# Maxima of the context scores by block diagonal keys, joint groups of maxima, and their split on GpSimd

**Profile.** How to read it: one execution, slowest core, us unless ns; L and a number is a source line. 1 busy time by engine, 2 the same in 40 slices (tenths; PEclk the granted TensorE clock), 3 DMA queues, 4 the chain that set the end, 5 groups by cost and what they waited for, 6 DMA issues and landing times.

```text
span 135.9 us, 2662 instructions; the slowest of 8 cores (133.9 to 135.9 us)
## 1 busy us (share of the span) xinstructions
PE 123.8 (91%) x1002; PEld 102.8 (76%) x1002; DVE 85.7 (63%) x273; ACT 61.6 (45%) x138; POOL 44.9 (33%) x69
## 2 busy tenths in 40 slices
PE   6747999899999789999999998899999999999990
PEld 6636988478899666667879997799787659888680
DVE  2523557355445999773574999763287485669872
ACT  4214365839467348783445814557511662050100
POOL 8600560002999900000280002426000999340000
PEclk9999999999999999999999999999999999999999
DMA  3899999720000039200000000000000000000002
GB/s 110 139 263 325 309 374 296 281 107 2 0 0 0 0 135 381 109 5 0 0 0 5 0 0 0 2 7 0 0 0 0 5 0 0 0 5 0 0 0 77
DMA packets 3920, 9.98 MB, mean 73 GB/s; under 512 B 1247, under 2 KB 2244, under 8 KB 3268
## 3 DMA queue, kind: packets, MB, share of 16 engines
q1 hardware_dynamic: 3764, 9.80, 22.6%
q10 hardware_dynamic: 144, 0.02, 0.1%
HBM read 9.55 MB, written 0.26 MB: 72 GB/s over the span
## 4 chain that ended last, share of the span: by engine, by line
PE 61%; DVE 22%; DMA 6%; issue 3%; ACT 3%; POOL 2%; SPq 1%; DVEq 0%; POOLq 0%
PE ring L1154 13%; PE ring L1144 8%; DMA w<-in_weights 6%; PE obank L1165 5%; PE ring L1253 4%; DVE mxv L902 4%; PE ring L1248 4%; PE ring L1311 4%; PE ring L1281 3%; PE ring L1319 3%; PE ring L1342 2%; DVE stats L787 2%; PE ring L1365 2%; DVE X L1112 2%; PE ring L1193 2%
## 5 line engine op out<-in xcount | busy, mean ns | idle before, releaser
L1144 PE MATMUL ring<-busy 128*128 128x256 f32 x164 | 27.6, 310 | 1.8 <-POOL busy L480 1.1
L1144 PEld LDWEIGHTS ring<-busy 128*128 128x128 f32 x164 | 23.0, 204 | 3.5 <-issue 1.2
L663 ACT ACTIVATE probs<-ring 77x512 f32<-77x512 f32 (+1 forms) x32 | 16.9, 595 | 6.6 <-PE ring L1319 6.3
L507 POOL TENSOR_TENSOR rstd<-mv,half_neg 128x1 f32<-128x1 f32 x6 | 3.3, 553 | 35.4 <-DVE mv L792 35.4
L522 POOL TENSOR_TENSOR w_lo<-w,w_hi 128x512 fp32r<-128x512 f32 x8 | 10.2, 1305 | 10.9 <-DVE mpad L920 10.9
L618 ACT ACTIVATE q_hi<-ring,col 128x256 fp32r<-128x256 f32 (+1 forms) x12 | 5.1, 426 | 13.3 <-PE ring L1154 13.0
L874 DVE SCALAR_TENSOR_TENSOR q_lo<-ring,col,q_hi 128x256 fp32r<-128x256 f32 (+1 forms) x12 | 4.9, 419 | 9.6 <-ACT q_hi L618 9.5
L902 DVE TENSOR_REDUCE mxv<-ring 128x2 f32<-128x512 f32 x16 | 9.9, 683 | 1.7 <-PE ring L1284 1.7
L551 POOL TENSOR_TENSOR w_lo<-w,w_hi 128x512 fp32r<-128x512 f32 x8 | 9.9, 1275 | 0.0
L899 DVE TENSOR_REDUCE mxv<-ring 128x4 f32<-128x308 f32 x16 | 6.8, 471 | 4.3 <-PE ring L1281 4.2
L1248 PE MATMUL ring<-q_hi,sel 128*128 128x256 f32 (+1 forms) x48 | 9.4, 292 | 0.0
(11 more groups left out here) (209 smaller groups left out, 284.0 us busy)
## 6 DMA issues: line engine op xcount, KB each, us to landing
w<-in_weights SPq DMA_DIRECT2D x4, 1024.0 KB, 12.1
w<-in_weights SPq DMA_DIRECT2D x6, 256.0 KB, 9.4
w<-in_weights SPq DMA_DIRECT2D x2, 768.0 KB, 12.1
row<-in_rows SPq DMA_DIRECT2D x1, 1408.0 KB, 10.7
X<-in_x SPq DMA_DIRECT2D x1, 256.0 KB, 3.7
w_raw<-in_w_t SPq DMA_DIRECT2D x1, 256.0 KB
out<-X SPq DMA_DIRECT2D x2, 128.0 KB, 1.7
ctx_raw<-in_ctx SPq DMA_DIRECT2D x1, 77.0 KB
```

Of the source, the lines that this page charges most:

```text
L663: a_.activation(probs[s][0:np_, 2 * (gb % 2) + row_half(s, ph[3]), :], b[0:np_, :], ACT.Exp, scale=QSCALE).then_inc(c.counted("act_read", ...
L1144: mm(b[:, 0:2 * P], busy[:, 0:P], busy[:, :], start=True, stop=True)
```

**Timings so far.**

| what | value |
|---|---|
| time, median of 3 runs (range) | 136.44 us (136.36 to 136.48) |
| the profiled execution, its span on the slowest core | 137.83 us, 135.9 us |
| spans of the cores | 133.9 to 135.9 us |
| busy: PE, DVE, ACT, POOL | 123.8, 85.7, 61.6, 44.9 us |
| chain that ended last: PE, DVE, DMA, ACT, POOL | 61%, 22%, 6%, 3%, 2% |
| granted TensorE clock, slowest core | 1.0 |
| one reduction of maxima (L899 context, L902 own keys) | 471 ns, 683 ns |
| the two operations of negmax, two streams (L916, L920) | 0.29 us, 0.30 us |
| one GpSimd operation on 128x1 (L507) | 553 ns |
| one split of 512 weight columns on GpSimd (L522) | 1305 ns |

**Task.**

```python
x = x + L0_xattn(layernorm(x), ctx)   # cross attention, self attention, GELU feed-forward, each with residual and norm
x = x + L0_ffn(layernorm(x))          # FP8-quantized linear layer
x = x + L1_xattn(layernorm(x), ctx, mask)   # masked cross attention
x = x + L1_ffn(x)                     # 8 experts, the best 2 weighted

def attention(q_in, kv_in, mask):     # 256 queries, D = 256, 16 heads of 16; 77 context keys, or 256 of its own
    q, k, v = heads(q_in @ qw + qb), heads(kv_in @ kw + kb), heads(kv_in @ vw + vb)
    scores = q @ k.T / 4 + mask
    probs = softmax(scores)           # exp(s - max) / sum
    return merge(probs @ v)
```

**Patch.** For the context attentions the keys are copied into Kd, a tile with two heads' keys in a block diagonal: the rows of one head half hold their keys in one block of 78 columns and zeros in the other. One product of all 128 rows then gives the scores of two heads, and a phase "mx" has four products instead of eight. The maxima of both streams lie in one tile mxv, in four groups per attention. "negmax" is gone; a phase "split" on GpSimd copies the maxima of a group rounded and subtracts, and the sign has moved into sel_max. "mt" multiplies the padded group by a rounded identity, for both streams at once, into obank[1] instead of the ring. In the context attentions two groups go together. The projection of the values goes into obank[0] instead of the ring in attentions 0 and 1. The order of phases, KEEP_UP, some places of copies and of weight splits change with it; gelu_hi shares Ks.

```diff
-             1: [("k", a), ("q", a), ("ks", a, 0), ("qs", a, 0), ("ks", a, 1), ("mx", a, 0), ("mx", a, 1), ("qs", a, 1)],
+             1: [("k", a), ("q", a), ("ks", a, 0), ("qs", a, 0), ("ks", a, 1), ("mx", a, 0), ("mx", a, 2), ("split", a, 0), ("qs", a, 1)],
...
-    values = [("vproj", a)] if a < 2 else []
+    values = [("vproj", a, s) for s in STREAMS] if a < 2 else []
...
+    def split(g):
+        return [("split", a, g)]
+
+    def mt(g):
+        return [("mt", a, g)]
+
 
     if ctx:
-        scores = maxima(0, 1) + [("negmax", a, 0)] + values + maxima(2) + [("mt", a, 0)] + maxima(3)
-        scores += [("negmax", a, 1)] + ex(0, 0, 1) + [("mt", a, 1)] + ([("b_split",)] if a == 2 else []) + ex(1, 0, 1) + pv(0, 0, 1)
+        scores = maxima(0, 1) + split(1) + values + maxima(2) + mt(1) + ex(0, 0) + maxima(3) + split(3) + ex(0, 1) + mt(3) + ex(1, 0)
+        scores += ([("b_split",)] if a == 2 else []) + pv(0, 0, 1) + ex(1, 1)
         scores += [("o_t", a, 0)] + pv(1, 0, 1) + [("ot", a, 0)]
     else:
-        scores = maxima(2, 3) + [("negmax", a, 0)] + values + maxima(4) + [("mt", a, 0)] + maxima(5)
-        scores += ex(0, 0) + maxima(6) + ex(0, 1) + maxima(7) + [("negmax", a, 1)] + ex(1, 0) + pv(0, 0) + ex(1, 1)
-        scores += [("mt", a, 1)] + pv(0, 1) + [("w8_setup", 0)] + ex(2, 0, 1) + pv(1, 0, 1) + [("o_t", a, 0)]
-        scores += ex(3, 0, 1) + pv(2, 0, 1) + [("ot", a, 0)] + pv(3, 0, 1)
+        scores = maxima(1) + values[:1] + maxima(3) + split(1) + maxima(4) + mt(0) + ex(0, 0) + values[1:] + maxima(6) + split(2)
+        scores += mt(1) + ex(1, 0) + maxima(5) + ex(0, 1) + maxima(7) + split(3) + mt(2) + ex(1, 1) + pv(0, 0) + ex(2, 0) + pv(0, 1)
+        scores += pv(1, 0) + mt(3) + ex(3, 0) + [("w8_setup", 0)] + pv(1, 1) + [("o_t", a, 0)] + ex(2, 1) + ex(3, 1) + pv(2, 0, 1)
+        scores += [("ot", a, 0), ("w8_setup", 1)] + pv(3, 0, 1)
     return stack + scores + [("o_t", a, 1), ("ot", a, 1), ("ao_t", a), ("oproj", a)]
...
-    if name == "mt":
-        return ["dve"] if ph[2] else ["act"]
...
-    if name == "ex":
+    if ph == ("ks", 0, 0):
+        return ["dve"] if s == 1 else ["act"]
...
+def group_of(a, u):
+
+    return u if ATT[a]["ctx"] else 2 * (u // 4) + u % 2
...
+def last_of_group(a, g):
+
+    return g if ATT[a]["ctx"] else 4 * (g // 2) + 2 + g % 2
...
+def on_scalar(a, g):
+
+    return g < 2 or a == 1 and g < 3
...
+def groups_until(a, g):
+
+    return (g - 1, g) if ATT[a]["ctx"] else (g,)
...
-    ('z_t', 0): (24, 0), ('q', 0): (4, 0), ('mx', 0, 0): (0, 1), ('mt', 0, 0): (2, 0), ('mt', 0, 1): (3, 0),
+    ('z_t', 0): (24, 0), ('q', 0): (4, 0), ('mx', 0, 0): (0, 1), ('mt', 0, 1): (3, 0), ('mt', 0, 3): (1, 0),
...
-    ('mt', 2, 0): (2, 0), ('mt', 2, 1): (3, 0), ('ot', 2, 0): (1, 0),
+    ('mt', 2, 1): (2, 0), ('mt', 2, 3): (1, 0), ('ot', 2, 0): (1, 0),
...
 
-        Ks_01, Ks_2 = both("Ks_01_", [P, NHP, S], F32R), both("Ks_2_", [P, NHP, NKP], F32R)
...
         Vx_01, Vx_2 = both("Vx_01_", [P, TT, HC, HD + 1]), both("Vx_2_", [P, 1, HC, HD + 1])
-        Ks, Vx = (Ks_01, Ks_01, Ks_2), (Vx_01, Vx_01, Vx_2)
-        mxv = both("mxv", [P, TT, 2, 2, 2])
-        mpad = both("mpad", [P, 2, TT, P], F32R)
-        max_t = both("max_t", [P, 2, S], F32R)
+        Vx = (Vx_01, Vx_01, Vx_2)
+        mxv = sb("mxv", [P, 2, TT, 8])
...
-        gelu_hi = both("gelu_hi", [P, FB // 2, S], F32R)
+        gelu_hi = Ks
...
             for s in STREAMS:
+                g.memset(Kd[s][:, :, :, :].bitcast(F32), 0.0).then_inc(preset, 1)
+            for s in STREAMS:
...
+                if ph[0] == "split":
+
+                    a, gr = ph[1:]
+                    if ph == ("split", 0, 1):
+                        eng.wait_ge(preset, N_PRESET)
+                    for s in STREAMS:
+                        if c.unread(s, ("mx", a, last_of_group(a, gr))):
+                            eng.wait_ge(*c.reader(s, ("mx", a, last_of_group(a, gr))))
+                    new = groups_until(a, gr)
+                    maxima = mxv[:, gr // 2, :, :].rearrange("p t (u m) -> p u t m", u=2)[:, new[0] % 2:gr % 2 + 1, :, :]
+                    pads = mpad[:, new[0]:gr + 1, :, :].rearrange("p u t (m r) -> p u t m r", r=32)
+                    g.tensor_copy(pads[:, :, :, :, 0], maxima).then_inc(max_rounded, len(new))
+                    eng.wait_ge(max_rounded, 4 * a + gr + 1)
+                    g.tensor_tensor(pads[:, :, :, :, 1], maxima, pads[:, :, :, :, 0].bitcast(F32), ALU.subtract).then_inc(max_split, len(new))
+                if ph == ("split", 0, 3):
+
+                    g.tensor_tensor(row[:, R_E1, :], row[:, R_E1, :], row[:, R_SOB, :], ALU.add).then_inc(rows_ready, 1)
+                    g.tensor_tensor(row[:, R_E2, :], row[:, R_E2, :], row[:, R_FOB, :], ALU.add).then_inc(rows_ready, 1)
+                    for s in STREAMS:
+                        g.tensor_tensor(X[:, s, :], X[:, s, :], row[:, R_E3, :], ALU.add).then_inc(c.counted("x_biased", s), 1)
+                if ph[0] == "split" and ph[1] == 1 and ph[2] < 2:
+
+                    i = SPLITS - 2 + ph[2]
+                    eng.wait_ge(ffn_hi_ready, i + 1)
+                    g.tensor_tensor(w_lo[:, split_cols(i)], w[:, split_cols(i, SPLIT_FIRST)], w_hi[:, split_cols(i)].bitcast(F32),
+                                    ALU.subtract).then_inc(ffn_lo_ready, 1)
...
-                            for i in range(SPLITS):
+                            for i in range(SPLITS - 2):
...
-                    a_.activation(sel_max[:, :, :], const[:, K_MAX:K_MAX + 2].unsqueeze(2).to_broadcast([P, 2, P]), ACT.Copy).then_inc(sel_ready, 1)
+                    a_.activation(sel_max[:, :, :], const[:, K_MAX:K_MAX + 2].unsqueeze(2).to_broadcast([P, 2, P]), ACT.Copy, scale=-1.0).then_inc(sel_ready, 1)
...
                             ins.then_inc(c.counted("hi_ready" if i == projected(ph)[-1][0] else "act_step", s), 1)
+                elif ph == ("mx", 0, 0):
+
+                    a_.activation(ident_r[:, :], ident, ACT.Copy).then_inc(ident_ready, 1)
+                elif name == "vproj" and ph[1] < 2:
+                    a = ph[1]
+                    kt = ATT[a]["kt"]
+                    np_ = P if kt == 2 else NK
+                    if ph[2] == 1:
+                        eng.wait_ge(v_full, a + 1)
+                        for s in STREAMS:
+                            a_.activation(Vx[a][s][0:np_, 0:kt, :, 0:HD], obank[0][0:np_, s * S:s * S + kt * P].rearrange("p (t h d) -> p t h d", t=kt, d=HD),
+                                          ACT.Copy).then_inc(v_copied, 1)
...
                         if ATT[a]["ctx"]:
-                            o, v = Ks[a][s][:, :, 0:NKP], b[:, 0:NHP * NKP].rearrange("p (h k) -> p h k", h=NHP)
+                            if a == 0:
+                                eng.wait_ge(preset, PRESET_PADS)
+                            for p in range(2):
+                                v = b[half_rows(p), 0:NHP * NKP].rearrange("p (h k) -> p h k", h=NHP)
+                                a_.activation(Kd[s][half_rows(p), :, p ^ s, :], v, ACT.Copy).then_inc(c.counted("act_read" if p else "act_step", s), 1)
                         else:
-                            o, v = Ks[a][s][:, 2 * ph[2]:2 * ph[2] + 2, :], b[:, :].rearrange("p (h k) -> p h k", h=2)
-                        a_.activation(o, v, ACT.Copy).then_inc(c.counted("act_read", s), 1)
+                            o, v = Ks[s][:, 2 * ph[2]:2 * ph[2] + 2, :], b[:, :].rearrange("p (h k) -> p h k", h=2)
+                            a_.activation(o, v, ACT.Copy).then_inc(c.counted("act_read", s), 1)
...
-                elif name == "mt" and ph[2] == 0:
-                    for s in STREAMS:
-                        if c.news("bank_full", s, JOB_OF[ph] + 1):
-                            eng.wait_ge(sems["bank_full"][s], JOB_OF[ph] + 1)
-                        b = bank[s][JOB_OF[ph] % RING]
-                        a_.activation(max_t[s][:, ph[2], :], b[:, 0:S], ACT.Copy).then_inc(c.counted("act_read", s), 1)
+                elif name == "mt" and on_scalar(*ph[1:]):
+                    eng.wait_ge(max_turned, 4 * ph[1] + ph[2] + 1)
+                    for gr in groups_until(*ph[1:]):
+                        at = gr % len(groups_until(*ph[1:])) * S
+                        a_.activation(max_t[:, gr, :], obank[1][:, at:at + S], ACT.Copy).then_inc(max_copied, 1)
                 elif name == "o_t" and ph[2] == 1:
...
+                elif ph == ("ks", 0, 0):
+                    s = 1
+                    if c.news("bank_full", s, JOB_OF[ph] + 1):
+                        eng.wait_ge(sems["bank_full"][s], JOB_OF[ph] + 1)
+                    b = bank[s][JOB_OF[ph] % RING]
+                    eng.wait_ge(preset, PRESET_PADS)
+                    for p in range(2):
+                        u = b[half_rows(p), 0:NHP * NKP].rearrange("p (h k) -> p h k", h=NHP)
```

(163 more changed lines are left out.)

1 line of the change is left out of this document (removed).

**Effect.** The kernel now needs 5.4% more time.

The changed kernel takes 144.05 us (143.71 to 144.25, 4 runs) against 136.4 us beside it on the same chip: a ratio of 1.0543, with a 95% interval of 1.0515 to 1.0571. The forecast was 133.6 us, with 0.07 for slower.

The account below looks back on a forecast made before the run. TensorE was taken as the busiest engine in all three attentions, but paced by the maxima. Savings of 1.4 + 0.7 + 1.1 - 0.4 = 2.8 us were to bring 136.44 to 133.6 us, range 131.9 to 135.5 us.

Parts of the forecast that it names:

- The order was counted as a gain: Context attentions: exponentials start sooner, in the third near 104.0 instead of 105.29, and its first weighted sum precedes the last exponentials.
- 0.7 us for the first attention: First attention: exponentials start hardly earlier but no longer stop before its second half; 0.7 us saved.
- 1.4 us for the third: Third attention: cheaper maxima phases and turns, earlier exponentials and the first weighted sum moved ahead; 1.4 us saved.
- TensorE's idle time: Second attention: TensorE has only 1.5 us of idle time to give up.
- Four wide products at half of eight narrow ones: Context attentions: four 128-row products take about half of eight 64-row ones; four phases give back about 1.1 us.
- Cheaper turns: Context attentions: two turns as single-pass products instead of FP32 transposes give back about 0.4 us.
- the 0.6 us in the second: Second attention: cheaper turns take 0.6 us off TensorE's work.
- GpSimd's split: Each split: two GpSimd operations, smallest 553 ns, about 1.2 us with hand-over, replace four VectorE operations of 0.59 us in all.
- the rival that I named: GpSimd's splits take 2 us or more, all three attentions start exponentials late: 137.4 us; chance of slower 0.07.
- the early start: Second attention: first exponentials follow four maxima phases instead of six and start near 49.3 instead of 51.10.
- 1.1 us saved less 0.4 us: Second attention: 1.1 us gained, 0.4 us lost where five weight-setup operations now stand before the last normalization.

**Why the prediction was wrong.**

The main cause of the slowdown is the new order of phases in the two attentions on the context, and what it does to TensorE's clock. With only that order put back the kernel took 137.13 us, against 144.05 us changed and 136.4 us before: 6.9 of the 7.65 us. About 3.1 us of it stands on cores at full clock too (spans of 138.2 and 135.1 us); the rest is TensorE's clock: with its waits filled by products without use and the new order left as it is, the kernel took 140.85 us, 3.2 us less.

- **The order was counted as a gain: the step that failed.** The change lets exponentials start before the last group of maxima is computed and moves the first weighted sum ahead of the last exponentials. The forecast took 0.7 us for the first attention and 1.4 us for the third, in part for this order; at full clock they became 1.87 us and 0.73 us longer. The first exponentials of the third did start 1.0 us sooner (1.3 was forecast), but the last ended 0.8 us later, since the last maxima phase stood on TensorE behind a product that waits for the first group's copy (in the first attention it started at 21.26 us, with the order back at 20.11 us). ScalarE then stopped 1.53 us for the late group and 0.53 us behind the weighted sum in the first attention, where the forecast had it no longer stop before its second half. In the third attention the kernel before kept TensorE busy for all 13.30 us, so only work taken off TensorE could shorten it, and exponentials that start sooner could not. With the last maxima phase alone moved ahead again the kernel took 139.23 us and full-clock cores went from 138.2 to 136.8 us; the place of the weighted sum is the other 1.7 us, down to 135.1 us.
- **The clock was left out, a term put at nothing.** The forecast counted TensorE's idle time only as time to give up and had no term for its clock. In the changed kernel TensorE was busy 4.14 of the 5 us before 25 us, and then ran at 1.2 GHz for some 10 us on the slowest core, 4.0 us of span. With 14 products without use in those waits and nothing else changed, every core kept 2.4 GHz there in the profiled execution and the kernel took 140.85 us. Some cores of the changed kernel kept 2.4 GHz with the same waits; what sets them apart stays open. The Trainium skill, page "TensorE: Matmul & The Clock Gate", Part 1, says that the half rate is the default and that activity lifts it; the trace agrees in part: the stretch got 0.50 with the waits on the slowest core and 1.00 with them filled, but also 1.00 with the waits on another core.
- **Four wide products at half of eight narrow ones: mis-sized.** In the third attention four products of 156 columns took 0.41 us, and eight of 78 columns on half the rows 0.57 us, so four phases give back 0.64 us instead of 1.1 us. With the narrow products put back into the kernel of 137.13 us, full-clock cores spanned 1.1 us more, over both context attentions (0.79 us of it in the third); products of half the cost would have made it 2.2 us. The narrow ones were already run two at a time: 71 ns each, where a wide one takes 102 ns. The Trainium skill, page "TensorEngine Tiling (Array Packing)", section Tiling Modes, says that different tiles of the array can load weights and multiply in parallel; the trace agrees: the two products of a pair start 2 to 5 ns apart.
- **Cheaper turns: wrong.** In the third attention a turn of four products by the rounded identity holds TensorE for 0.50 us, one of four FP32 transposes held it for 0.44 us. The 0.4 us counted in the context attentions were not there. Nor were the 0.6 us in the second: its four turns hold TensorE for 0.37 us each, where two held it for 0.59 us each.
- **GpSimd's split: over-priced, and the rival that I named was not it.** The two operations take about 0.20 and 0.22 us, not 0.55 us each, and from the end of the last reduction to the start of the turn a split took 0.79 us, not 1.2 us, let alone the 2 us of the rival that the forecast named. TensorE still waits 0.67 us for it at the third attention's first turn, but with the order back and the splits left on GpSimd that attention is 0.64 us shorter than before.
- **The second attention: the early start came, the gain did not.** The forecast had 1.1 us saved less 0.4 us; the stretch became 0.56 us longer. Its exponentials did start 2.7 us sooner after the projections, but ended only 0.46 us sooner. Sixteen reductions on VectorE still set the pace, and the turn of the last group stood behind two weighted sums: its split ended at 55.23 us and its copy started at 56.98 us on a full-clock core. VectorE then did the five setup operations ahead of the last normalization. Putting them back ahead of the last exponentials regained 0.13 us: that copy starts 20.0 us after the projections instead of 18.8 us before the change, VectorE takes them up behind it, and they lie on the chain there too. No run moves the last turn forward, so the cause of the rest is read from the trace and not shown.
- **Small terms not seen.** Zeroing the block diagonal tile stands ahead of the first reciprocal root on GpSimd and starts the kernel 0.68 us later; four key copies on ScalarE instead of two stand ahead of the third attention's query features, whose projection starts 0.45 us later. Moving ScalarE's other work away brought 0.46 us back, moving the zeroing nothing.

With the order put back the new operations gain 0.64 us in the third attention, less than the losses at the start (0.56 us), in the second attention (0.58 us) and ahead of the third (0.44 us) together. That is why even then the kernel is 0.5% slower than before.

**What to carry to other kernels.**

Before moving work ahead on an engine, ask what the moved work waits for and which other engine's next input stands behind it; an earlier first start is worth nothing if the last one ends later. A new wait on TensorE is to be priced twice, once by its length and once by the clock: here three waits of 0.25 to 0.68 us in one stretch brought half clock on some cores and cost 3 to 4 us. And price two half-array products that run side by side as a pair before replacing them with a wide one: here a pair took 0.14 us and the wide product 0.10 us.

**What was not expected of the hardware.**

- In the changed kernel the half clock starts at different points on the cores of the same execution, or not at all (means of 0.964, 0.976, 0.988 and 1.000), though each runs the same program.
- With the old order and the narrow products, the clock of three cores fell from about 104 us on in the profiled execution, in the third attention (and some cores had a mean clock of 0.941 or less in all six executions); with the old order and the wide products it held, though TensorE was idle for longer. The kernel before has the same narrow products and held full clock there in its profiled execution, with TensorE busy for all of 102 to 106 us on core 6. Windows of the narrow kernel, a core whose clock then falls, and of the wide one (length, busy time of TensorE, its weight loads, VectorE, ScalarE and GpSimd, granted clock, DMA share, GB/s):

```profile
102.00:104.00 2.00, 1.79 (x16) 1.41 (x16) 1.20 (x3) 0.17 (x1) 0.44 (x2) 1.00 0.00 0
104.00:106.00 2.00, 2.00 (x13) 1.12 (x14) 0.86 (x2) 0.49 (x2) 0.08 (x1) 0.60 0.00 0
```

```profile
102.00:104.00 2.00, 1.72 (x12) 1.41 (x12) 0.63 (x2) 0.66 (x2) 0.23 (x1) 1.00 0.00 0
104.00:106.00 2.00, 2.00 (x20) 1.15 (x19) 0.48 (x2) 1.08 (x2) 1.21 (x3) 1.00 0.00 0
```

  Busy time alone does not tell which falls. Whether it is the rows that a product fills, or something outside these cores, was not settled.
- A VectorE operation of 0.42 us took 1.23 us while GpSimd zeroed a tile, so moving that zeroing beside it gained nothing.
